# A recommendation tower on one core: two more tables looked up by products, seven row gathers fewer, and the order of TensorE's work recast

### What is the reference?

```python
e = stack([tbl_0[ids[:, 0]], ..., tbl_25[ids[:, 25]]], axis=1)        # 512 x 26 x 128
combined = concatenate([dense[:, None, :], e], axis=1)                # 512 x 27 x 128
interactions = einsum('bfd,bgd->bfg', combined, combined)             # 27 x 27 for each sample
z = concatenate([dense, interactions[:, iu, ju]], axis=1)             # the 351 pairs above the diagonal
h = concatenate([z, dense], axis=1)                                   # 607
h = maximum(h @ W_top1 + b_top1, 0)                                   # 512
h = maximum(h @ W_top2 + b_top2, 0)                                   # 256
y = h @ W_top3                                                        # 1
```

### What does the change do?

Table 25 joins the six that are looked up for all tiles. Tables 2 and 3, of 1250 rows, take its old place: gathered for tile 0, looked up for tiles 1 to 3. The last three of the seven are looked up in two halves of the batch; the second halves and the late tables are done during tile 0's later stages. GpSimd issues 19 gathers for tile 0 and 17 for each later tile, in five groups. The ids are spread over the partitions after four dummy products, and ten more dummies follow. A tile's pair products come in two halves with other TensorE work between. ScalarE and VectorE follow the new order, and ScalarE empties all banks in tiles 0 and 1. The weights' loads are issued at other places.

```diff
-ONE_HOT_TABLES = [0, 10, 11, 16, 18, 23]
-LATE_TABLE = 25
+ONE_HOT_TABLES = [0, 10, 11, 16, 18, 23, 25]
+LATE_TABLES = [2, 3]
...
     def features(t, g):
-        return [m for m in groups[g] if not (m == 1 and looked_up_at(t) > N_ONE_HOT)]
+        return [m for m in groups[g] if not (t and 1 <= m <= N_LATE)]
...
-    WHOLE = N_ONE_HOT - 2
+    WHOLE = N_ONE_HOT - 3
     units = [(n, 0, batch) for n in range(WHOLE)]
-    units += [(WHOLE, 0, HALF_BATCH), (WHOLE + 1, 0, HALF_BATCH), (WHOLE, HALF_BATCH, HALF_BATCH)]
-    units += [(N_ONE_HOT, P, batch - P), (WHOLE + 1, HALF_BATCH, HALF_BATCH)]
+    units += [(n, 0, HALF_BATCH) for n in range(WHOLE, N_ONE_HOT)]
+    units += [(n, HALF_BATCH, HALF_BATCH) for n in range(WHOLE, N_ONE_HOT)]
+    units += [(n, P, batch - P) for n in range(N_ONE_HOT, len(LOOKED_UP))]
...
         [[("look", 0)], [("move", 0), ("look", 1)], [("move", 1), ("look", 2)], [("move", 2), ("look", 3)],
-         [("look", 4), ("move", 3), ("look", 5), ("move", 4), ("move", 5)]],
-        [[("look", 6)], [("move", 0)], [("move", 1)], [("move", 2), ("look", 7), ("move", 3)], [("move", 4)],
-         [("move", 5)]],
-        [[], [("move", 0)], [("move", 1), ("look", 8)], [("move", 2), ("move", 3)], [("move", 4)], [("move", 5)]],
-        [[], [("move", 0)], [("move", 1)], [("move", 2), ("move", 3)], [("move", 4)], [("move", 5)]],
+         [("look", 4), ("move", 3)], [("look", 5), ("move", 4)], [("look", 6)]],
+        [[("look", 7)], [("move", 0), ("look", 8)], [("look", 9)], [("move", 1), ("look", 10)],
+         [("move", 2), ("move", 3), ("look", 11)], [("move", 4)]],
+        [[("move", 0)], [("move", 1)], [("move", 2)], [("move", 3)], [("move", 4)]],
+        [[("move", 0)], [("move", 1)], [("move", 2)], [("move", 3)], [("move", 4)]],
...
-            keep_busy(14)
+            keep_busy(4, ps_ids[0])
             pe.wait_ge(s_row_of_ids, 1)
             pe.wait_ge(s_ids_float, 1)
             for n in range(4):
                 spread_ids(n)
+            keep_busy(10, ps_t[1][:].rearrange("p a s -> p (a s)"))
             for part in range(len(JOBS[0])):
                 run(0, part)
                 if part + 4 < len(LOOKED_UP):
                     spread_ids(part + 4)
+
+            grams(0, 0)
             run(1, 0)
-
-
-            for t in range(tiles):
-                more = t + 1 < tiles
-                if t:
-                    run(t, 5)
+            pe.wait_ge(s_wd_sum, 1)
+            dense_part(0)
+            grams(0, 1)
+            run(1, 1)
+            pair_turn(0)
+            run(1, 2)
+            pe.wait_ge(s_w, 16 * 2)
+            layer1(0)
+            for part in range(3, 6):
+                run(1, part)
+            pe.wait_ge(s_w2, 16 * 3)
+            for t in range(1, tiles):
+                grams(t, 0)
+                if t < tiles - 1:
+                    layer2(t - 1)
+                dense_part(t)
+                if t < tiles - 1:
                     layer3(t - 1)
-                grams(t, 0)
                 grams(t, 1)
-                if t == 0:
-                    pe.wait_ge(s_wd_sum, 1)
-                dense_part(t)
+                if t < tiles - 1:
+                    run(t + 1, 0)
                 pair_turn(t)
-                if more:
+                if t < tiles - 1:
                     run(t + 1, 1)
+                layer1(t)
+                if t < tiles - 1:
                     run(t + 1, 2)
-                if t == 0:
-                    pe.wait_ge(s_w, 16 * 5)
-                layer1(t)
-                if more:
+                    if t == tiles - 2:
+                        layer2(t)
                     run(t + 1, 3)
-                layer2(t)
-                if t == tiles - 2:
-
-                    keep_busy(9)
-                if more:
+                    if t == tiles - 2:
+                        keep_busy(9, ps_g[:, 0, :])
+                        layer3(t)
                     run(t + 1, 4)
+            layer2(tiles - 1)
             layer3(tiles - 1)
```

More of the change, by code:

```diff
@@ L19 @@
 GATHER_GROUP = 4
-ONE_HOT_TABLES = [0, 10, 11, 16, 18, 23]
-LATE_TABLE = 25
-GATHERED_TABLES = [LATE_TABLE] + [n for n in range(N_TABLES) if n not in ONE_HOT_TABLES + [LATE_TABLE]]
-LOOKED_UP = ONE_HOT_TABLES + [LATE_TABLE]
+ONE_HOT_TABLES = [0, 10, 11, 16, 18, 23, 25]
+LATE_TABLES = [2, 3]
+GATHERED_TABLES = LATE_TABLES + [n for n in range(N_TABLES) if n not in ONE_HOT_TABLES + LATE_TABLES]
+LOOKED_UP = ONE_HOT_TABLES + LATE_TABLES
+N_LATE = len(LATE_TABLES)
 N_ONE_HOT = len(ONE_HOT_TABLES)
@@ L56, in dlrm_tower @@
     tiles = batch // P
-    rows = tables[ONE_HOT_TABLES[0]].shape[0]
     KR = 125
-    chunks = rows // KR
+    chunks = [tables[n].shape[0] // KR for n in LOOKED_UP]
+    most_chunks = max(chunks)
     SPREAD = KR // 16 * 16
@@ L64, in dlrm_tower @@
     assert n1 == 4 and n2 == 2 and tiles == 4
-    assert all(tables[n].shape[0] == rows for n in LOOKED_UP) and rows == KR * chunks
+    assert all(tables[n].shape[0] == KR * c for n, c in zip(LOOKED_UP, chunks))
+    assert len(set(chunks[:N_ONE_HOT])) == 1 and len(set(chunks[N_ONE_HOT:])) == 1
     moved = 1 + N_GATHERED
@@ L70, in dlrm_tower @@
     NG = len(groups)
+    assert NG == 5 and moved == NG * GATHER_GROUP and N_LATE < GATHER_GROUP - 1
     def looked_up_at(t):
-        return N_ONE_HOT + (t > 0)
+        return N_ONE_HOT + (N_LATE if t else 0)
     def features(t, g):
-        return [m for m in groups[g] if not (m == 1 and looked_up_at(t) > N_ONE_HOT)]
+        return [m for m in groups[g] if not (t and 1 <= m <= N_LATE)]
     def gathers(t, g):
@@ L119, in in_bank, with emptied_by_vector @@
         return len([k for parts in numbered for part in parts for k, used, _, _ in part if used == bank and k < jobs])
+    def emptied_by_vector(t, bank):
+        return t > 1 and bank == 1
     def jobs_until(t):
@@ L139, in dlrm_tower @@
         ident = sb("ident", [P, P])
-        minus_row = sb("minus_row", [KR, 1])
+        minus_row = [sb(f"minus_row{i}", [KR, 1]) for i in range(2)]
         idx = sb("idx", [P, tiles, N_GATHERED], I32)
@@ L143, in dlrm_tower @@
         ids_float = sb("ids_float", [len(LOOKED_UP), batch], F32R)
-        row_of_ids = sb("row_of_ids", [len(LOOKED_UP), len(LOOKED_UP), KR], F32R)
+        row_of_ids = sb("row_of_ids", [len(LOOKED_UP), len(LOOKED_UP)], F32R)
         warm = sb("warm", [KR, 1])
         chunk_of = sb("chunk_of", [KR, len(LOOKED_UP), batch])
[L147 to L150, removed]
+        table = [sb(f"table{i}", [KR, most_chunks, P]) for i in range(RING)]
+        table_hi = [sb(f"table_hi{i}", [KR, most_chunks, P], F32R) for i in range(RING)]
+        table_lo = [sb(f"table_lo{i}", [KR, most_chunks, P], F32R) for i in range(RING)]
+        one_hot = [sb(f"one_hot{i}", [KR, max(chunks[n] * samples for n, _, samples in units)], F32R) for i in range(RING)]
         looked_up = sb("looked_up", [P, len(LOOKED_UP), batch])
@@ L178, in dlrm_tower, with one_hot_of, bias_of @@
         ps_y = ps_t[0][0:1, 3, :]
+        def one_hot_of(u):
+            n, _, samples = units[u]
+            return one_hot[u % RING][:, 0:chunks[n] * samples].rearrange("p (c s) -> p c s", c=chunks[n])
+        def bias_of(n):
+            return minus_row[0 if n < N_ONE_HOT else 1]
         def turned_to(rows):
@@ L239, in copies @@
                 return [(looked_up[:, n, at:at + samples], bank.rearrange("p a s -> p (a s)")[:, 0:samples])]
-            group = features(t, what)
-            at = group[1 if what == 0 else 0]
+            at = [m for m in features(t, what) if m][0]
             last = groups[what][-1] + 1
@@ L259, in _ @@
                     sp.wait_ge(s_lo, i - RING + 1)
[L260 to L271, removed]
+                rows_of = tables[n].rearrange("(p c) d -> p c d", c=chunks[i])
+                to = table[i % RING][:, 0:chunks[i], :]
+                sp.dma_start(to[0:SPREAD], rows_of[0:SPREAD]).then_inc(s_table[i], 16)
+                sp.dma_start(to[SPREAD:KR], rows_of[SPREAD:KR]).then_inc(s_table[i], 16)
+                if i == N_ONE_HOT - 3:
+                    sp.dma_start(wd[:], w_dense.rearrange("s p n -> p s n")).then_inc(s_wd, 16)
+                if i == N_ONE_HOT:
+                    sp.dma_start(wp[:], w_pairs.rearrange("a p n -> p a n")).then_inc(s_w, 16)
+                    sp.dma_start(b1s[:], b1).then_inc(s_w, 16)
+            sp.dma_start(w2s[:], w2.rearrange("(c p) n -> p c n", p=P)).then_inc(s_w2, 16)
+            sp.dma_start(w3s[:], w3).then_inc(s_w2, 16)
+            sp.dma_start(b2s[:], b2).then_inc(s_w2, 16)
             for t in range(1, tiles):
@@ L283, in _ @@
             pool.memset(ident[:], 0.0).then_inc(s_const, 1)
-            pool.iota(minus_row[:], [[0, 1]], base=0, channel_multiplier=-chunks,
-                      allow_small_or_imprecise_dtypes=True).then_inc(s_const, 1)
+            for bias, c in zip(minus_row, (chunks[0], chunks[-1])):
```

(132 more changed lines are left out.)

32 lines of the change are left out of this document (15 added, 17 removed).

### What did one profiled run look like?

How to read it: one execution, slowest core, us unless ns; L and a number is a source line. 1 busy time by engine, 2 the same in 40 slices (tenths; PEclk the granted TensorE clock), 3 DMA queues, 4 the chain that set the end, 5 groups by cost and what they waited for, 6 DMA issues and landing times.

```text
span 123.4 us, 3476 instructions
## 1 busy us (share of the span) xinstructions
PE 95.7 (78%) x1522; PEld 84.2 (68%) x1522; DVE 57.0 (46%) x134; ACT 36.3 (29%) x66; POOL 80.9 (66%) x86
## 2 busy tenths in 40 slices
PE   5954999999999079999857982937679749846793
PEld 5933777778998079998645872825669649746691
DVE  6069999758499825155305322070044401512312
ACT  4253046956874002403204220401023222000221
POOL 5877887888887777787877878787787878200000
PEclk9995599999999955999999999596557985999999
DMA  3992754567249512221121212112121212000000
GB/s 91 275 234 65 215 162 128 178 199 221 59 137 284 141 52 60 69 64 43 48 64 48 85 45 64 43 43 69 48 64 48 64 43 64 21 5 5 5 0 1
DMA packets 5890, 10.95 MB, mean 89 GB/s; under 512 B 2129, under 2 KB 3153, under 8 KB 5875
## 3 DMA queue, kind: packets, MB, share of 16 engines
q1 hardware_dynamic: 3122, 5.57, 15.9%
q0 software_dynamic: 2464, 5.05, 14.7%
q10 hardware_dynamic: 288, 0.11, 0.3%
HBM read 10.72 MB, written 0.00 MB: 87 GB/s over the span
## 4 chain that ended last, share of the span: by engine, by line
PE 52%; POOL 22%; issue 15%; DMA 5%; DVE 4%; ACT 1%; POOLq 0%
POOL e L302 21%; PE ps_x L519 13%; PE ps_g L549 8%; PE ps_t L519 7%; DMA e<-tbl,idx 5%; PE ps_h L586 5%; PE ps_g L535 4%; PE ps_x L528 4%; PE ps_h L561 3%; DVE one_hot L404 2%; PE ps_t L599 1%; PE ps_t L574 1%; PE ps_t L607 1%; PE ps_g L616 1%; DVE products L428 1%
## 5 line engine op out<-in xcount | busy, mean ns | idle before, releaser
L302 POOL DMA_INDIRECT e<-tbl,idx x77 | 79.5, 1032 | 23.9 <-issue 22.6
L549 PE MATMUL ps_g<-eT 128*32 128x27 f32 x1024 | 14.0, 207 | 11.1 <-issue 10.4
L404 DVE TENSOR_SCALAR one_hot<-chunk_of 125x512 fp32r<-125x512 f32 (+2 forms) x72 | 21.3, 366 | 0.0
L549 PEld LDWEIGHTS ps_g<-eT 128*32 128x32 f32 x1024 | 12.2, 122 | 13.3 <-issue 11.8
L528 PE MATMUL ps_x<-ident,e 128*128 128x128 f32 x72 | 12.6, 301 | 8.3 <-DMA e<-tbl,idx 8.2
L528 PEld LDWEIGHTS ps_x<-ident,e 128*128 128x128 f32 x72 | 9.5, 157 | 10.3 <-issue 10.3
L317 ACT COPY eT<-ps_x 128x512 f32<-128x512 f32 (+3 forms) x13 | 10.2, 819 | 17.3 <-PE ps_x L528 17.3
L519 PE MATMUL ps_x<-one_hot,table_hi 125*128 125x256 f32 (+2 forms) x48 | 11.1, 380 | 3.3 <-DVE one_hot L404 3.1
L428 DVE STREAM_TRANSPOSE products<-ps_g 128x416 f32<-128x416 f32 (+1 forms) x8 | 4.6, 612 | 19.5 <-PE ps_g L549 19.5
L586 PE MATMUL ps_h<-pairs,wp 117*128 117x128 f32 x96 | 11.7, 280 | 0.1
L395 DVE COPY eT<-ps_x 128x512 f32<-128x512 f32 (+2 forms) x12 | 9.4, 805 | 5.1 <-PE ps_x L528 5.1
(11 more groups left out here) (49 smaller groups left out, 82.3 us busy)
## 6 DMA issues: line engine op xcount, KB each, us to landing
table<-tbl SPq DMA_DIRECT2D x7, 448.0 KB
e<-tbl,idx POOLq DMA_INDIRECT x77, 2.5
wp<-w_pairs SPq DMA_DIRECT2D x1, 702.0 KB
wd<-w_dense SPq DMA_DIRECT2D x1, 512.0 KB, 5.0
w2s<-w SPq DMA_DIRECT2D x1, 512.0 KB
table<-tbl SPq DMA_DIRECT2D x7, 52.0 KB
e<-dense SPq DMA_DIRECT2D x3, 64.0 KB, 1.8
e<-dense ACTq DMA_DIRECT2D x1, 64.0 KB, 4.3
```

What stands on the lines that cost most here:

```text
L302: pool.indirect_dma_start(e[:, m, :], None, tables[GATHERED_TABLES[m - 1]], bass.IndirectOffsetOnAxis(ap=idx[:, t, m - 1:m].bitcast(U32), ...
L404: last = dve.tensor_scalar(one_hot[u % RING][:, c, 0:samples], chunk_of[:, n, at:at + samples], float(c), None, ALU.is_equal)
L549: last = pe.matmul(ps_g[q * PAD:(q + 1) * PAD, half, j * N_FEATURES:(j + 1) * N_FEATURES], eT[:, s, :], eT[:, s, 0:N_FEATURES], start=True ...
```

### What were the times without the change?

| | |
|---|---|
| time, median of 3 runs (lowest to highest) | 125.33 us (124.11 to 125.98) |
| the profiled execution's own time | 125.09 us |
| its span | 123.4 us |
| TensorE (PE) products, busy | 95.7 us, 78% |
| GpSimd (POOL), busy | 80.9 us, 66% |
| VectorE (DVE), busy | 57.0 us, 46% |
| ScalarE (ACT), busy | 36.3 us, 29% |
| chain that ended last | PE 52%, POOL 22%, issue 15%, DMA 5%, DVE 4% |
| granted TensorE clock, mean | 0.875 |

### What was expected?

GpSimd's row gathers were taken to set the pace from tile 0 to the last tile: 125.3 us less 9.3, plus 2 to 4 for the wait, plus 1 for the tail, gave 119.0 us, range 115.0 to 122.5.

### What happened to the run time?

The kernel now needs 1.7% more time.

The changed kernel took 127.99 us in the median of four runs (126.03 to 129.69), the kernel before 125.03 us on the same chip; the ratio is 1.0169, with a 95% interval of 1.0104 to 1.0233. It is slower by 1.7%. (Ratios leave out executions with a lower TensorE clock that are over 1.5% longer; the medians hold all runs.)

The account below looks back on a forecast made before the run.

Parts of the forecast that it names:

- Seven gathers at 1.33 us, 9.3 us off: GpSimd's row gathers, tile 0 to the last: 77 become 70, at 1.33 us each, so 9.3 us off its path.
- Tile 0's pair products near 34.5 us: TensorE's start: ids spread some 3.5 us sooner, so first pair products begin near 34.5 us instead of 37.93.
- GpSimd waits 3 to 4 us: Tile 1's second-group transposes come at about 54 us, GpSimd has issued tile 1 at about 50: 3 to 4 us wait.
- Late lookups of 3.5 us, half lookups of 1.95: Added TensorE work before tile 1's transposes: three half lookups of 1.95 us each, two late lookups near 3.5 us each.
- One more microsecond in the tail: Behind the last gather: about 1 us more, as dense products stand between the two halves of the last pair products.
- The other side: Slower case: TensorE's clock drops to half in tiles 1 and 2, TensorE limits each tile, 128 us; slower by over 2% 0.06.

### Why was the prediction wrong?

The prediction was 119.0 us; the change made the kernel slower, 127.99 against 125.03 us (ratio 1.0169, 1.0104 to 1.0233). The main cause: TensorE became the limit of the kernel, with 14.7 us of lookups between tile 0's and tile 1's pair products where there had been 2.8, and loads that were issued earlier held up tile 0's last gathers just ahead of it. The loads made the loss: with them held back alone the kernel took 124.39 us (ratio 0.9826), a little faster than before. TensorE's path kept the gain away: with the two late lookups cut to a fifth on all engines as well, and twelve gathers left out, it took 120.73 us.

The prediction added three terms: seven gathers off GpSimd's path, a wait of GpSimd for TensorE (after an earlier start), and a longer tail. As written, they give 119 to 121 us, so 119.0 is the lower end of its own sum.

- **Seven gathers at 1.33 us, 9.3 us off.** Count and price were near: GpSimd's busy time and issue gaps fell from 102.1 to 94.1 us, 8.0 us. What failed is the step behind it, that GpSimd goes on setting the pace to the end. The stage of tiles 1 and 2 did shorten, by 10.6 us (48.5 to 37.9), but TensorE set its length: it waited for no gather there. Leaving out twelve more gathers in the changed kernel left it at 126.04 us, with GpSimd through 9.3 us sooner.
- **Tile 0's pair products near 34.5 us.** They began at 46.22 us (37.93 before), the largest miss. The ids were spread at 3.57 us, near the forecast, but the first lookup started only 1.2 us sooner, not 3.5: its one-hot rows were there at 8.1 us, and the ten dummy products ahead of it lasted until it began, at 9.85. And the prediction did not look at the loads in the diff: the late tables, w_pairs and w2, 2,464 KB, were now issued from 26.3 to 32 us, and the last gather of tile 0 took 9.62 us to land. TensorE stood for 6.14 us, and then made a lookup in 3.43 us at half clock that takes 1.92 us at full clock. With the loads held back the start was 37.84 us: even so not 34.5, since one more half lookup (1.92 us) and the copy of the looked-up rows into the slots (1.8 us from its end to the pair products) were not in the estimate.
- **GpSimd waits 3 to 4 us.** It waited 7.6 us, 6.3 of them at the place that was named (tile 2's second group, for tile 1's transposes). With the loads held back the wait was 2.0 us. The mechanism was right; the size followed in the main from the late start.
- **Late lookups of 3.5 us, half lookups of 1.95.** The prices were near: 3.50 and 3.78 us, and 1.91 us at full clock (half of the 3.65 us from which the prediction took its 1.95 is 1.83). But they entered the sum only through GpSimd's wait, and stand on TensorE's own path behind it: tile 0's pair products to tile 1's took 26.9 us instead of 21.7, and 30.6 with the loads held back. Cutting the late ones on all engines took 3.6 us off this stage; cutting 32 of their products alone changed nothing in the time that could be measured (ratio 0.9798 against 0.9826).
- **One more microsecond in the tail.** Counted from the start of the last gather, as the prediction did, the tail grew by 2.1 us, from 19.3 to 21.4, because TensorE came to its last transposes only at 109.19 us, without waiting for that gather. The dense products do stand in the last chain now (1.09 us), but from tile 3's pair products to the end the span took 14.6 us instead of 15.3, because a gap in the middle of these products shrank from 2.55 to 0.64 us.
- **The other side.** The prediction's case for a slower kernel was TensorE as the limit of each tile, through a clock dropped to half in tiles 1 and 2, at 128 us. TensorE did become the limit, but not through the clock there: between tile 0's and tile 1's pair products the granted clock was 0.94 against 0.84 before, and from there to tile 3's 0.95 against 0.82. That the time came out at 128 us is luck; the loads issued early, which that case did not name, are worth 3.4% of it.

The crowded loads alone did not slow the old kernel. With the same loads, issued 1 to 2 us later than in the changed one, it took 125.36 us (ratio 0.9907, 0.9854 to 0.996), though its first pair products began 4.3 us later: a gap in these products was 2.2 us shorter, and TensorE then waited 2.1 us less for the next tile's first gathers, so GpSimd, which set the pace there, was not held up.

What the new order of TensorE's work costs by itself, with the pair products parted and more hand-offs to ScalarE and VectorE, was not measured.

### What carries over to other kernels?

When work moves from the engine that sets the pace to another one, sum up the other engine's path over the whole kernel, waits included, before booking the gain: here 8.0 us of gathers left GpSimd, and TensorE, which had 8.2 us of waiting for gathers to take new work into, got 11.9 us more of lookups in one stage, ahead of all of these waits. A load that is moved forward is part of the change as well: look at which small transfers are under way then, and whether the engine that waits for them has slack. And cut a suspected piece of work on all engines that carry it; cutting its products alone showed nothing in the time, as VectorE's share of it took their place in the chain.

### What did the runs show of the hardware?

A gather of 128 rows of 512 bytes, which took 3.08 us from its start on GpSimd to its landing at the end of the kernel before, took 9.62 us beside 2,464 KB of loads, of which 1,137 KB were issued only after it had begun. With the same loads, issued 1 to 2 us later, in the old kernel it took 7.61 us.

TensorE's pair products have gaps that no semaphore explains ("issue"): 2.14 us with the loads held back, at 44.02 us and in the middle of their traffic, and none over 0.32 us at the same place in the kernel after, where the traffic was over. In the kernel before there was one of 3.59 us at 40.36 us, behind loads issued at 34 us. That it is instructions being fetched behind the loads is only argued. The Trainium skill (Runtime: NRT & Kernel Launch, "Instruction fetch mechanics") says that each sequencer fetches its next instructions by a DMA queue of its own while it works. The profile lists two queues for instructions, with 12 and 4 packets; no run here shows which gap belongs to which of them, and such gaps also come when the DMA engines are nearly idle (2.55 us at 109.48 us in the kernel before, at a DMA share of 0.01).
